# The expert layers of a routed feed-forward run between the last heads of attention

## The edit

The layers of the experts move into the pairs 4 and 5 of attention. A group is 4 of the 29 tiles, and each of the 8 chunks of these pairs has one group. `pb` has a second place in every block, behind the values. In a group's chunk stand there the turned tokens (block 1), the first layer in two tasks of two tiles (blocks 2 and 3), and in block 0 of the next chunk the second layer. VectorE adds the biases as it reads the bank out; ScalarE applies Gelu to the whole group at once in block 4, 7, 6 or 5. The matmuls of the layers are made by halves of 64 rows (`tile_position`), without the one-row matmul for the bias. The 16 gathers are issued by GpSimd every sixth unit from pair 6, unit 8 on. ScalarE multiplies with the gates, VectorE adds to `y` in the last chunk, and the output is stored chunk by chunk. The loops over the pairs are written out.

```diff
+MOE_FROM = PAIRS - 4
+def group_in(i, c):
+    g = CH * (i - MOE_FROM) + c
+    return g if 0 <= g < XG else None
@@ pb_tasks
-    if last:
-        free = [q for q in out if out[q] is None and q > (1, 2)]
-        for m in range(XG):
-            out[free[m]] = (SORTED, m)
+        before, g = group_in(i, c - 1), group_in(i, c)
+        if before is not None:
+            out[c, 0, 1] = (OUT, before)
+        if g is not None:
+            out[c, 1, 1] = (SORTED, g)
+            for k in range(2):
+                if hidden_tiles(2 * g + k):
+                    out[c, 2 + k, 1] = (HID, 2 * g + k)
+GELU_BLOCK = (4, 7, 6, 5)
+GATHER_FROM = (MOE_FROM + 2) * UNITS + T // 2
+GATHER_STEP = 6
@@ SyncE
-            sp.wait_ge(y_done, T)
-            sp.dma_start(out[0].rearrange("(t p) d -> p t d", p=P), y[:, :, :]).then_inc(y_out, 16)
+            for c in range(CH):
+                sp.wait_ge(y_done, c + 1)
...
+                sp.dma_start(out[0, QB * c:QB * (c + 1), :].rearrange("(t p) d -> p t d", p=P),
+                             y[:, TC * c:TC * (c + 1), :]).then_inc(y_out, 16)
@@ GpSimd
+            for i in range(PAIRS):
                 for c in range(CH):
                     for u in range(T):
                         sum_probs(i, c, u)
...
+                        t, rest = divmod(unit - GATHER_FROM, GATHER_STEP)
+                        if not rest and 0 <= t < T:
+                            gather(t)
-            pool.wait_ge(ys_out, 16 * (MT // 4 + 1))
-            for t in range(T):
-                pool.indirect_dma_start(xn[:, t, :], None, ys_dram,
@@ TensorE
+            def hidden(m):
+                for n in hidden_tiles(m):
+                    for f in range(FH):
+                        for half in range(2):
+                            at = f * P + half * HALF
+                            mm = pe.matmul(pb[rows(half), (n % 2 * FH + f) * P:(n % 2 * FH + f + 1) * P],
+                                           w1_sb[n % TC][:, at:at + HALF], xs[:, n, :],
+                                           start=True, stop=True, tile_position=(0, half * HALF))
+                return mm
+            def outputs(g):
+                for n in tiles_of(g):
+                    k = n % TC
+                    for f in range(FH):
+                        for half in range(2):
+                            mm = pe.matmul(pb[rows(half), k * P:(k + 1) * P],
+                                           hid[:, k, f, half * HALF:(half + 1) * HALF], w2_sb[k][:, f, :],
+                                           start=(f == 0), stop=(f == FH - 1), tile_position=(0, half * HALF))
+                return mm
-                        pb_task(i, par, first, last, c, b)
+                        pb_task(i, par, first, last, c, b, 0)
...
                         for k in range(BLOCK):
                             values(vpar, cv, BLOCK * bv + k)
+                        pb_task(i, par, first, last, c, b, 1)
-            with pe.Fori(0, MT // 4) as i:
-                for u in range(4):
-                    hidden((u + 1) % 4, 4 * i + u + 1, 32 * (i + 1 + (u + 1) // 4))
-                    outputs(u, 4 * i + u)
-            outputs(0, MT - 1)
@@ ScalarE
+            def gelu(g):
+                act.wait_ge(pb_done, group_at(HID, tiles_of(g)[-1] // 2))
+                n = len(tiles_of(g))
+                act.activation(hid[:, 0:n, :, :], hid[:, 0:n, :, :], ACT.Gelu).then_inc(h_done, 1)
+            def weight(q):
+                act.wait_ge(gate_done, 2)
+                act.wait_ge(gathered[q], 16 * TC)
+                for t in range(TC * q, TC * (q + 1)):
+                    a = act.activation(xn[:, t, :], xn[:, t, :], ACT.Copy, scale=gate[:, t:t + 1])
+                a.then_inc(weighted, 1)
@@ VectorE
+                            elif kind == HID:
...
+                                dve.tensor_tensor(hid[:, k0:k0 + n, :, :],
+                                                  pb[:, 0:n * FH * P].rearrange("p (j f q) -> p j f q", f=FH, q=P),
+                                                  b1_t[:, k0:k0 + n, :].unsqueeze(3).to_broadcast([P, n, FH, P]),
+                                                  ALU.add).then_inc(pb_done, 1)
+                            elif kind == OUT:
...
+                                dve.tensor_tensor(xs[:, TC * m:TC * m + n, :],
+                                                  pb[:, 0:n * P].rearrange("p (j d) -> p j d", d=D),
+                                                  b2_t[:, 0:n, :], ALU.add).then_inc(pb_done, 1)
+                        if last and c == CH - 1 and b >= BLOCKS - CH:
...
+                            dve.tensor_tensor(y[:, part, :], xn[:, part, :], y[:, part, :], ALU.add).then_inc(y_done, 1)
```

More of the change, by code:

```diff
@@ L53 @@
 CW = TILES + MT
-KEY, QRY, VAL, DEN, SPREAD, PROJ, MROW, SORTED, LOGITS, PREFIX = range(10)
+KEY, QRY, VAL, DEN, SPREAD, PROJ, MROW, SORTED, HID, OUT, LOGITS, PREFIX = range(12)
 def near_window(c, kt):
@@ L135, in max_tasks, with tiles_of, hidden_tiles, pb_tasks @@
     return out
-def pb_tasks(first, last):
-    out = {(c, b): None for c in range(CH) for b in range(BLOCKS)}
+def group_in(i, c):
+    g = CH * (i - MOE_FROM) + c
+    return g if 0 <= g < XG else None
+def tiles_of(g):
+    return range(TC * g, min(TC * (g + 1), MT))
+def hidden_tiles(m):
+    return range(2 * m, min(2 * m + 2, MT))
+def pb_tasks(i):
+    first, last = i == 0, i == PAIRS - 1
+    out = {}
     for c in range(CH):
@@ L143, in pb_tasks, with pb_before, pb_count, pb_at @@
             for k, b in enumerate((1, 5)):
-                out[c, b] = (KEY if c < 2 else VAL, 2 * (c % 2) + k)
+                out[c, b, 0] = (KEY if c < 2 else VAL, 2 * (c % 2) + k)
         if not (last and c + 2 >= CH):
-            out[c, 2] = (QRY, c + 2)
+            out[c, 2, 0] = (QRY, c + 2)
         if first and c == 0:
-            out[c, 3] = (PREFIX, 0)
+            out[c, 3, 0] = (PREFIX, 0)
         else:
-            out[c, 3] = (DEN, c - 1)
-            out[c, 4] = (SPREAD, c - 1)
-            out[c, 6] = (PROJ, c - 1)
+            out[c, 3, 0] = (DEN, c - 1)
+            out[c, 4, 0] = (SPREAD, c - 1)
+            out[c, 6, 0] = (PROJ, c - 1)
         if not (last and c + 1 >= CH):
-            out[c, 7] = (MROW, c + 1)
-    if last:
-        free = [q for q in out if out[q] is None and q > (1, 2)]
-        for m in range(XG):
-            out[free[m]] = (SORTED, m)
[L159 to L168, removed]
+            out[c, 7, 0] = (MROW, c + 1)
+        before, g = group_in(i, c - 1), group_in(i, c)
[6 more added lines that the diff above has]
+                    out[c, 2 + k, 1] = (HID, 2 * g + k)
+    return dict(sorted(out.items()))
+PB_TASKS = [pb_tasks(i) for i in range(PAIRS)]
+def pb_before(i):
+    return sum(len(tasks) for tasks in PB_TASKS[:i])
+def pb_count(i, c, b, k):
+    return pb_before(i) + sum(1 for at in PB_TASKS[i] if at < (c, b, k))
+def pb_at(i, what):
+    return pb_before(i) + list(PB_TASKS[i].values()).index(what) + 1
+def group_at(kind, m):
+    return next(pb_at(i, (kind, m)) for i in range(PAIRS) if (kind, m) in PB_TASKS[i].values())
+GELU_BLOCK = (4, 7, 6, 5)
+GATHER_FROM = (MOE_FROM + 2) * UNITS + T // 2
+GATHER_STEP = 6
 def max_before(i, first, c, b):
@@ L175, in max_before @@
     return MAXES * (CH * i + c + 1) + EARLY * (b + 1)
[L178 to L185, removed]
 ARRIVAL = (0, 3, 2, 1)
@@ L228, in build @@
         relb = sb("relb", [P, NB // H, H])
-        wide = sb("wide", [P, max(2 * S, MT * P)])
+        wide = sb("wide", [P, 2 * S])
         y = sb("y", [P, T, D])
@@ L356, in build @@
         scattered = sem("scattered")
-        tile_in = [sem(f"tile_in{u}") for u in range(4)]
+        w1_in = sem("w1_in")
+        w2_in = sem("w2_in")
         xs_in = sem("xs_in")
-        h_ready = sem("h_ready")
         h_done = sem("h_done")
-        e_ready = sem("e_ready")
-        e_copied = sem("e_copied")
         ys_out = sem("ys_out")
         gathered = [sem(f"gathered{c}") for c in range(CH)]
+        weighted = sem("weighted")
         y_done = sem("y_done")
@@ new lines, in load_second_layer, with behind_outputs @@
+            def load_second_layer(g):
+                for n in tiles_of(g):
+                    e = expert_of(n)
+                    sp.dma_start(w2_sb[n % TC][:, :, :],
+                                 w2[bass.ds(e, 1)].rearrange("a (f p) d -> p (a f) d", p=P)).then_inc(w2_in, 16)
+                    sp.dma_start(b2_t[:, n % TC, :], b2[bass.ds(e, 1)].to_broadcast([P, D])).then_inc(w2_in, 16)
+            def behind_outputs(i, c):
+                g = group_in(i, c - 1)
+                if g is None:
+                    return
+                sp.wait_ge(pb_done, group_at(OUT, g))
+                if g + 1 < XG:
+                    load_second_layer(g + 1)
+                n = len(tiles_of(g))
+                sp.dma_start(ys_dram[TC * g * P:(TC * g + n) * P, :].rearrange("(j p) d -> p j d", p=P),
```

(130 more changed lines are left out.)

92 lines of the change are left out of this document (35 added, 57 removed).

## What the kernel has to compute

```python
xn = _layernorm(x)
# attention, 16 heads, relative bias
q, k, v = heads(xn @ Wq), heads(xn @ Wk), heads(xn @ Wv)
scores = jnp.einsum('bhqd,bhkd->bhqk', q, k) + bias
attn = jax.nn.softmax(scores, axis=-1)
a = merged(jnp.einsum('bhqk,bhkd->bhqd', attn, v)) @ Wo
# experts, on the same xn
logits = xn @ router_w
assignments = jnp.argmax(logits, axis=-1)
weights = jnp.take_along_axis(jax.nn.softmax(logits, axis=-1), assignments[:, None], axis=1)[:, 0]
hid = jax.nn.gelu(jnp.einsum('nd,edf->nef', xn, w1) + b1, approximate=False)
all_out = jnp.einsum('nef,efd->ned', hid, w2) + b2
sel = all_out of the assigned expert, times weights
return x + a + sel
```

## Baseline

| what | value |
|---|---|
| median of 3 runs | 1489.94 us |
| the profiled execution | 1490.72 us |
| its span | 1488.8 us |
| mean granted TensorE clock | 0.952 of full speed |
| busy: TensorE matmul, weight load | 1425.3, 817.3 us |
| busy: VectorE, ScalarE, GpSimd | 876.7, 697.4, 1180.3 us |
| HBM traffic | 24 GB/s over the span |

### Its profile

One profiled execution on the slowest core, in us unless ns is written; L12 is line 12 of the kernel. 1 busy time (PEld: TensorE's weight loads), 2 busy tenths in 40 slices (PEclk: granted clock), 3 DMA queues, 4 the chain that ended last, 5 costly groups with the idle time before them and its releaser, 6 DMA issues.

```text
span 1488.8 us, 29073 instructions
## 1 busy us (share of the span) xinstructions
PE 1425.3 (96%) x10501; PEld 817.3 (55%) x10502; DVE 876.7 (59%) x1889; ACT 697.4 (47%) x1103; POOL 1180.3 (79%) x538
## 2 busy tenths in 40 slices
PE   6899999999999999999999999999999999998991
PEld 3545555555555555555555555555555555554781
DVE  8676656666666656666576656666676666650111
ACT  2454445554455445445554445444554455443330
POOL 0489999988888878888888878898888889897004
PEclk9899999999999999999999999999999999998555
DMA  6000100001000100001000100000000300010342
GB/s 164 0 5 13 42 29 5 7 1 54 1 8 2 54 3 4 6 18 38 1 8 2 54 3 4 6 33 23 1 3 2 105 2 1 1 30 0 92 124 68
DMA packets 42235, 37.83 MB, mean 25 GB/s; under 512 B 7313, under 2 KB 38417, under 8 KB 42098
## 3 DMA queue, kind: packets, MB, share of 16 engines
q1 hardware_dynamic: 41074, 33.89, 7.5%
q0 software_dynamic: 1024, 2.10, 0.5%
HBM read 29.93 MB, written 6.05 MB: 24 GB/s over the span
## 4 chain that ended last, share of the span: by engine, by line
PE 93%; DVE 2%; POOL 2%; issue 1%; ACT 1%; DMA 0%; SPq 0%; POOLq 0%; ACTq 0%; DVEq 0%
PE sc L653 32%; PE ob L659 30%; PE mb L636 11%; PE pb L620 4%; PE pb L668 2%; PE pb L676 2%; PE pb L685 2%; PE pb L629 2%; PE sc L868 2%; PE pb L644 1%; PE ob L880 1%; PE pb L880 1%; POOL xs L588 1%; POOL p_sum L566 1%; PE ob L877 1%
## 5 line engine op out<-in xcount | busy, mean ns | idle before, releaser
L566 POOL TENSOR_TENSOR p_sum<-p_sum,probs 128x1024 f32<-128x1024 f32 x448 | 1066.6, 2381 | 106.2 <-ACT probs L973 57.2
L1155 DVE TENSOR_REDUCE mx<-mb 128x2 f32<-128x1024 f32 x331 | 404.7, 1223 | 233.0 <-PE mb L636 232.8
L659 PE MATMUL ob<-probs,v_sb 128*64 128x512 f32 x2048 | 487.9, 597 | 0.0
L975 ACT ACTIVATE probs<-sc 128x1024 f32<-128x1024 f32 x256 | 248.6, 1023 | 337.9 <-PE sc L653 196.0
L1160 DVE CUSTOM_DVE_ANT_0 mb<-mb,max_tables_sb 128x512 f32<-128x512 f32 x346 | 232.6, 710 | 156.3 <-issue 156.3
L972 ACT ACTIVATE probs<-sc,e_near 128x512 f32<-128x512 f32 x256 | 176.1, 688 | 300.9 <-PE sc L653 196.9
L659 PEld LDWEIGHTS ob<-probs,v_sb 128*64 128x64 f32 x2048 | 134.8, 137 | 199.7 <-issue 187.9
L636 PE MATMUL mb<-k_hi,q_hi 64*128 64x512 f32 x1008 | 229.3, 449 | 14.2 <-issue 5.2
L636 PEld LDWEIGHTS mb<-k_hi,q_hi 64*128 64x128 f32 x1008 | 95.3, 185 | 236.6 <-issue 150.5
L653 PE MATMUL sc<-q_hi,k_hi 64*128 64x512 f32 x1024 | 205.2, 396 | 0.0
L653 PE MATMUL sc<-q_lo,k_hi 64*128 64x512 f32 x1024 | 204.1, 394 | 0.0
(11 more groups left out here) (124 smaller groups left out, 897.4 us busy)
## 6 DMA issues: line engine op xcount, KB each, us to landing
max_tables_sb<-bias_by_distance SPq DMA_DIRECT2D x16, 576.0 KB, 4.5
w_sb<-in_L_ffn_w SPq DMA_DIRECT2D x58, 128.0 KB, 2.1
e_near<-bias_by_distance SPq DMA_DIRECT2D x16, 384.0 KB, 4.2
sorted_tokens<-zeros SPq DMA_DIRECT2D x1, 1856.0 KB, 11.6
sorted_outputs<-xs SPq DMA_DIRECT2D x7, 256.0 KB, 2.4
y<-in_L_attn_hidden_states SPq DMA_DIRECT2D x4, 256.0 KB, 3.3
out<-y SPq DMA_DIRECT2D x1, 1024.0 KB, 4.5
wqkv<-in_L_attn_Wk SPq DMA_DIRECT2D x8, 64.0 KB, 2.0
```

The costliest lines, as they stand in the source:

```text
L566: pool.tensor_tensor(s[:, :, :], s[:, :, :], ring(r)[:, :, :], ALU.add).then_inc(p_summed, 1)
L659: mm = pe.matmul(ob[rows(h), :], v_sb[vpar][:, u, rows(h)], ring(T * c + u)[:, h, :], start=(u == 0), stop=(u == T - 1), tile_position=(0, ...
L975: act.activation(p[:, :, :], s[:, :, :], ACT.Exp).then_inc(exp_done, 1)
L1155: dve.tensor_reduce(mx[c % 2][:, :, at, b], bank[:, :, :], AX.X, ALU.max).then_inc(mb_done, 1)
```

## Timing with the edit

Change in run time: -5.3%.

| | before | after |
|---|---|---|
| median | 1490.25 us (4 runs, 1484.79 to 1490.91) | 1409.24 us (4 runs, 1408.34 to 1411.15) |
| span of the profiled execution | 1488.8 us | 1406.5 us |
| mean granted clock | 0.952 | 0.992 |

The ratio is 0.9466 with a 95% interval of 0.9441 to 0.949: the kernel is 81 us faster, where 63 were forecast, and lies under the stated range.

The account below looks back on a forecast made before the run. TensorE was taken to bound the kernel where the layers go, GpSimd the last pair. The sum was 1489.9 - 111 + 3.5 (store) + 32 (layers) + 5 (last pair) + 8 (waits) = 1427 us, range 1413 to 1446.

Parts of the forecast that it names:

- What leaves the end: Behind attention: 86 us of layers at clock 0.50 and 25 us of gather, addition and store, 111 us, all leave.
- What the layers cost inside attention: On TensorE's path in attention, at full clock: sixteen half-width matmuls take 1.09 us, 29 times, 32 us for both layers.
- The waits, 8 us: In the layers' chunks: bank waits of perhaps 0.5 us in 24 places, Gelu stops of 3.6 us eight times, mostly slack.
- The loops, 0 us: Loops over the pairs: writing them out should change nothing.
- The last pair, 5 us: Last pair of attention: GpSimd, with about seven gathers joining its work, sets the pace, so 5 us is not given back.
- The store, 3.5 us: End of the kernel: a store of one chunk stays, estimated at 3.5 us.
- The rival by which the time would have ended on the other side: Crowded attention chunks: waits drop TensorE's clock to 0.50; two such chunks plus eight stalls give about 1545 us; slower 0.02.

## Afterwards

### Why the prediction was right or wrong

The direction was right. The size was too small: 63 us forecast, 81 measured, and the time lies under the range.

**What leaves the end.** The forecast took 111 us of layers, gather, addition and store off the end. That held: in the profiled execution before, 110.7 us lay between the end of the last addition of attention and the end of the span.

**What the layers cost inside attention.** The main cause of the gain is that 110.7 us left the end and only 34.3 us came back in attention for the layers and the turned tokens. The forecast had this mechanism. The same layers and turned tokens took 34.3 us more in nine chunks of attention, and TensorE's matmuls for them took 34.3 us; behind attention the layers alone had taken 80.8 us, and what followed them 29.8. With the layers cut inside attention so that 20.3 us of matmul time went and every wait stayed, the kernel became 20.4 us shorter. So little but TensorE's own time is paid there.

Why the old stage was so much dearer has two parts. The first is the one-row bias matmuls and the half clock that stood with them: the old kernel without these matmuls, and without the register load beside each, took 22 us less; its layers took 58.0 us, and the clock granted in them came back from 0.50 to a mean of 0.90. How much of the 22 us is the matmuls' own time and how much the clock was not separated. The second is waits: in these 58.0 us TensorE still waited 14.3 us for weights and 3.0 for ScalarE, where inside attention other matmuls fill such time. The wait ahead of the old stage is not what kept the clock low in it: with TensorE kept busy up to the first layer the layers began at 1.00, the clock fell all the same within 9 us, to a mean of 0.51 for the rest, and they took 77.8 us. On this the Trainium skill, "TensorE: Matmul & The Clock Gate", section "Loop structure matters more than you think", says that the loop nest decides whether matmuls stay at the full clock, and names dense matmul work with readouts beside it as the good case. The granted clock of 1.00 inside attention agrees. Its bad case is a long wait between matmuls, and with TensorE so kept busy the clock fell without any idle time over 1.74 us.

The forecast put 32 us on the layers, 29 tiles of sixteen half-width instructions at 1.09 us; it was 29.4.

**The waits, 8 us: the step that failed.** The forecast held that the second task of a block would wait for the bank in some 24 places, and that Gelu would hold the exponentials up and with them TensorE. The wait for the bank came in 2 places and was 1.8 us in all; TensorE idled 2.6 of the 365 us in which the layers ran, and the rise of the nine chunks is its matmul time. Gelu with its two table loads does stop the exponentials for 3.7 us, eight times, but with Gelu and all 16 of its loads replaced by a copy, 20.5 us of ScalarE, the kernel was only 1.2 us shorter.

**The loops, 0 us: the other step that failed.** The forecast gave no reason for its zero. A return to the start of the loop over the pairs left TensorE without work for 1.5 us in one trace and 2.7 in another (ScalarE and VectorE stood still too, GpSimd was still at sums that it had begun), and at the longer one TensorE's matmuls then also ran at the half clock for some 3 us. In the profiled execution the two returns cost 8.3 us, and the lengths of the chunks before, 45.19 and 44.87 us against 40.84, showed it before the change was run. With the loops alone written out the kernel took 1481.86 us against 1484.39, so 2.5 us less (1.5 to 4.6). That was beside runs of the kernel before that were 5.9 us faster than those from which the 81 us are measured (1484.39 against 1490.25), so the share of the loops in the 81 lies between about 2.5 us and the 8.3 of the profiled execution, and is not known closer.

**The last pair, 5 us.** The forecast held that GpSimd, with gathers on top of its sums, would keep the last pair from becoming shorter. It did, and by a little more: TensorE reached the end of the values 4.2 us earlier within the pair and then waited 11.1 us for the last sum instead of 4.9, so the pair became 1.9 us longer up to that sum. With the turned tokens' 4.9 us paid in the earlier chunks, that is 6.8 us where 5 were put. The pair held six gathers, not seven. With the gathers issued every fourth unit instead of every sixth, so that only two stood in the last pair, 1.7 us came back: GpSimd's whole work in the last two pairs counts, and it waited no more than 0.4 us in the last pair in either form.

**The store, 3.5 us.** From the end of the last addition to the end of the span it was 2.6.

In sum, for the profiled executions: 48.5 us of the 111 were forecast to come back and 28.4 did. The 20.1 between them are, within 0.1, waits 8, loop returns 8.3, layers 2.6, the kernel's start 2.2 and the store 0.9, less 1.8 for the last pair. The start differs by up to 3.3 us between executions with the same start (98.1 to 101.4 us to the first copy), so its 2.2 belong to no part of the change.

The rival by which the time would have ended on the other side, a clock at 0.50 in crowded chunks, did not occur: the granted clock in them is 1.00. By its own terms (two chunks of 41 us more and eight stalls of 5 us on top of 1427) it would have given about 1549 us, not 1545.

### What to carry to other kernels

Small matmuls that run at the half clock or wait for their loads in a stage of their own can cost little more than their own time among dense ones, if their readouts fit the slack of the other engines; price them at the full clock and by their own busy time, and look for the slack before putting a price on each wait. Compare the lengths of equal pieces (chunks, iterations) in the trace before: an odd one every n-th time points to the loop's return, and the loop written out alone tests it. When an engine other than the bottleneck is at 90% of a stage and gets more work, look at its total over several stages, since moving the work within them gains little.

### What the runs showed of the hardware

- A loop return left TensorE empty for 2.73 us in one execution and 1.49 us in another of the same loop; only after the longer one did TensorE run at the half clock. The cost of a chunk with a return was 45.19 against 42.32 us. On one chip the kernel before spread from 1480.83 to 1488.3 us (13 runs), and with its loops written out from 1479.66 to 1483.25 (10 runs); that this difference comes from the returns is likely, not shown.
- With TensorE kept busy up to the old stage, its granted clock fell from 1.00 to a mean of 0.51 in that stage, in which it was busy for 69.47 of 74 us by the profile, with short matmuls; without the one-row matmuls the same stage, busy for only 34.35 of 52 us, had a mean of 0.90. Of the two, the stretch with the lower busy share had the higher clock. What it is in the one-row matmuls, or in the register load that went with each, that does this was not tested.
